# Splitting the first routed tile's weights while rows are sent, and gathering tiles 0 and 1 from SyncE

**Profile.** How to read it: one execution, slowest core, us unless ns; L and a number is a source line. 1 busy time by engine, 2 the same in 40 slices (tenths; PEclk the granted TensorE clock), 3 DMA queues, 4 the chain that set the end, 5 groups by cost and what they waited for, 6 DMA issues and landing times.

```text
span 969.4 us, 16079 instructions
## 1 busy us (share of the span) xinstructions
PE 916.2 (95%) x6037; PEld 832.0 (86%) x6037; DVE 534.4 (55%) x929; ACT 490.0 (51%) x797; POOL 234.7 (24%) x135
## 2 busy tenths in 40 slices
PE   6899998999999999999999999981899999999995
PEld 3778776888888888889999999971899999999995
DVE  4754446322232233225566766654777777777772
ACT  4533234322242233225555555522788888888882
POOL 2100003030010000001113333323044444444443
PEclk9899999999999999999999999985899999999998
DMA  7210004979232002005456566305688888888862
GB/s 254 75 40 1 1 1 134 250 181 264 66 126 91 0 18 70 0 0 169 138 160 186 178 195 181 125 28 158 216 231 228 231 231 233 231 232 235 229 177 33
DMA packets 55552, 135.60 MB, mean 140 GB/s; under 512 B 8680, under 2 KB 25832, under 8 KB 55502
## 3 DMA queue, kind: packets, MB, share of 16 engines
q1 hardware_dynamic: 42878, 107.21, 36.6%
q0 software_dynamic: 12352, 27.43, 12.8%
q10 hardware_dynamic: 272, 0.26, 0.1%
HBM read 105.10 MB, written 29.79 MB: 139 GB/s over the span
## 4 chain that ended last, share of the span: by engine, by line
PE 88%; DVE 4%; DMA 3%; ACT 2%; issue 1%; POOL 1%; POOLq 0%; SPq 0%; ACTq 0%; DVEq 0%
PE bank L1153 27%; PE bank L1155 26%; PE bank L1154 26%; PE bank L1517 1%; DMA out<-big 1%; DMA big<-routed_x 1%; PE bank L1282 1%; PE bank L1454 1%; PE bank L1192 1%; PE bank L1435 1%; DMA routed_x<-rows,small 1%; PE bank L1363 1%; DVE w_lo L624 1%; PE bank L1220 1%; PE bank L1200 1%
## 5 line engine op out<-in xcount | busy, mean ns | idle before, releaser
L1153 PE MATMUL bank<-act_hi,w_hi 128*128 128x256 f32 (+2 forms) x912 | 294.6, 323 | 3.9 <-DVE act_lo L989 2.1
L1155 PE MATMUL bank<-act_hi,w_lo 128*128 128x256 f32 (+2 forms) x912 | 288.1, 316 | 0.0
L1154 PE MATMUL bank<-act_lo,w_hi 128*128 128x256 f32 (+2 forms) x912 | 288.0, 316 | 0.0
L630 DVE SCALAR_TENSOR_TENSOR h_lo<-bank,h_hi 128x512 fp32r<-128x512 f32 x192 | 132.3, 690 | 276.4 <-ACT h_hi L367 276.3
L367 ACT ACTIVATE h_hi<-bank 128x512 fp32r<-128x512 f32 x192 | 114.4, 597 | 330.1 <-PE bank L1155 267.5
L1153 PEld LDWEIGHTS bank<-act_hi,w_hi 128*128 128x128 f32 x912 | 176.2, 193 | 16.9 <-DVE act_lo L989 2.5
L1155 PEld LDWEIGHTS bank<-act_hi,w_lo 128*128 128x128 f32 x912 | 176.1, 193 | 10.5
L1154 PEld LDWEIGHTS bank<-act_lo,w_hi 128*128 128x128 f32 x912 | 176.4, 193 | 10.1
L1153 PE MATMUL bank<-h_hi,w_hi 128*128 128x512 f32 (+1 forms) x512 | 179.4, 350 | 2.7 <-DVE h_lo L630 2.7
L1154 PE MATMUL bank<-h_lo,w_hi 128*128 128x512 f32 (+1 forms) x512 | 173.0, 338 | 0.0
L1155 PE MATMUL bank<-h_hi,w_lo 128*128 128x512 f32 (+1 forms) x512 | 173.0, 338 | 0.0
(11 more groups left out here) (161 smaller groups left out, 948.8 us busy)
## 6 DMA issues: line engine op xcount, KB each, us to landing
raw<-in_w_moe SPq DMA_DIRECT2D x92, 512.0 KB, 4.8
raw<-in_w_ex SPq DMA_DIRECT2D x64, 512.0 KB, 4.1
routed_x<-rows POOLq DMA_DIRECT2D x2, 8385.0 KB, 44.1
raw<-in_w_sh SPq DMA_DIRECT2D x12, 512.0 KB, 4.1
big<-routed_x SPq DMA_DIRECT2D x22, 258.0 KB, 4.0
big<-in_moe_b SPq DMA_DIRECT2D x23, 128.0 KB, 5.3
big<-in_cond_w SPq DMA_DIRECT2D x8, 260.0 KB, 4.1
big<-in_xT SPq DMA_DIRECT2D x4, 512.0 KB, 5.1
```

The lines of the kernel that those rows point to most:

```text
L630: dve.scalar_tensor_tensor(h_lo[:, u % RING, :], bank[u % RING][:, :], 0.0, h_hi[:, u % RING, :].bitcast(F32), ALU.max, ALU.subtract).then ...
L1153: pe.matmul(out, a_hi, b_hi, start=start, stop=False, skip_group_check=True)
L1154: pe.matmul(out, a_hi, b_lo, start=False, stop=False, skip_group_check=True)
L1155: return pe.matmul(out, a_lo, b_hi, start=False, stop=stop, skip_group_check=True)
```

**Starting point.**

| what | value |
|---|---|
| time, median of 3 runs | 971.53 us (970.32 to 971.61) |
| the profiled execution's own time, and its span | 971.21 us, 969.4 us |
| TensorE busy, granted clock over the span | 916.2 us (95%), 0.967 |
| VectorE, ScalarE, GpSimd busy | 534.4, 490.0, 234.7 us |
| last send to `routed_x`: start, time to its end in the chain | 664.47, 6.96 us |
| TensorE's waits from 676 us on: for gathers; for `act_lo` | 19.0 us in 3 waits; 2.1 us in 1 |
| gathers of tiles 0 and 1 issued (ScalarE; SyncE) | 672.46; 672.24 |
| VectorE: split of a quarter (mean of 118); low half of a tile's tokens | 1.26 us; 0.69 us |
| turns of tiles 7, 8 and 9 in the chain | 755.87, 767.82, 779.77 |

**Reference program.**

```python
def _L1_ffn_ref(x, Wr, W1, b1, W2, b2):     # x: 8 x 256 tokens of 256
    logits = jnp.einsum('bsh,eh->bse', x, Wr)
    probs = jax.nn.softmax(logits, axis=-1)
    top_v, top_i = jax.lax.top_k(probs, K)              # K = 2 of E = 8
    top_v = top_v / jnp.sum(top_v, axis=-1, keepdims=True)
    out = jnp.zeros_like(x)
    for e in range(E):
        w_e = jnp.sum(jnp.where(top_i == e, top_v, 0.0), axis=-1)
        h = jnp.einsum('bsh,mh->bsm', x, W1[e]) + b1[e]
        h = jax.nn.gelu(h, approximate=False)
        y = jnp.einsum('bsm,hm->bsh', h, W2[e]) + b2[e]
        out = out + y * w_e[..., None]
    return out
```

**Modification.** ScalarE no longer waits for the table of rows and the last send before it loads the Gelu table and splits tile 0's weights, and it splits all four quarters there; VectorE likewise takes all four low halves ahead of tile 0's tokens. The gather of tile 0 goes from ScalarE's queue to SyncE's, ahead of that of tile 1.

```diff
@@ SyncE
             sp.wait_ge(tiles_done, 1)
             for par in range(2):
                 sp.wait_ge(sent[par], 16 * ROUTED * BATCHES // 2)
+            load_tokens(sp, 0, 0)
             load_tokens(sp, 1, 1)
             for t in range(1, XT):
                 load_tile(t, t, None)
@@ ScalarE
-            act.wait_ge(tiles_done, 1)
-            for par in range(2):
-                act.wait_ge(sent[par], 16 * ROUTED * BATCHES // 2)
-            load_tokens(act, 0, 0)
             act.activation(gl_m, gl_m, ACT.Gelu)
-            for q in range(2):
+            for q in range(QUARTERS):
                 split_hi(W_MO, 0, q)
...
             tokens_hi(0, 0)
-            for q in range(2, QUARTERS):
-                split_hi(W_MO, 0, q)
@@ VectorE
-            for q in range(2):
+            for q in range(QUARTERS):
                 split_lo(W_MO, 0, q)
...
             tokens_lo(0, 0)
-            for q in range(2, QUARTERS):
-                split_lo(W_MO, 0, q)
```

**Forecast.** It took a serial chain to bound the hand-over and TensorE to be the limit from the first routed tile on; 0.8 + 0.6 + 0.6 = 2.0 us off 971.53 gave about 969.5 us, range 968.0 to 971.0.

**Outcome.** Change in run time: -0.2%.

The changed kernel takes 968.11 us (median of 14 runs, 966.21 to 969.34). The kernel before, run beside it, takes 969.78 us (14 runs, 968.65 to 971.61): 1.67 us less, ratio 0.998, 95% interval 0.9972 to 0.9989. The 971.53 us shown ahead of the prediction was the median of three of those runs.

What follows compares the result with a forecast made beforehand.

Steps and rivals of the forecast that it cites:

- First step: Before the first routed product: weights and table load fall into the wait for the sends, freeing VectorE; 0.8 us off.
- Second step: Tile 0's gather, moved to SyncE, lands after 3.0 us instead of 3.5, so the turn comes about 0.6 us earlier.
- Third step: At the third turn, GpSimd's bias product moves away from VectorE's split, so tile 2's gather comes earlier; 0.6 us off.
- The way to a slower time: Tile 1's weights share DMA engines with the gathers, tile 0's lands 3 us later, giving 972.6 us; slower had chance 0.08.

Runs made afterwards that it cites:

- the early splits alone: Kernel before with Gelu table and tile 0's weight splits moved ahead of the tokens, tile 0's gather left on ScalarE's queue: 969.07 us, ratio 1.0001.
- the queue move alone: Kernel before with only tile 0's gather moved from ScalarE's to SyncE's queue, ahead of tile 1's: 967.96 us, ratio 0.9982.
- the early table alone: Kernel before with one line moved, the Gelu table load put ahead of ScalarE's waits: 969.89 us, ratio 1.0005.
- the six kernels without a gain: Kernel before; with early splits, early table, later bias product, or queue move with ScalarE busy; changed kernel gathering tile 1 first: ratios 0.9995 to 1.0005.
- the first four experiments: Queue move, early splits, early table and later bias product, each alone against the kernel before (median 969.24 us): ratios 0.9982, 1.0001, 1.0005, 1.0003.

**Why the prediction was right or wrong.**

**The main cause.** The gain of 1.67 us comes from taking tile 0's gather off ScalarE's queue. That edit alone gave 967.96 against 969.24 us, ratio 0.9982 (0.9971 to 0.9992), within noise the same as the whole change's 0.998, while the early splits alone gave 1.0001 (0.9989 to 1.0013). How the move pays is read from the traces. The first routed product waits for two chains: the tokens (gather, turn, split) and the weights (ScalarE's table load and high halves, VectorE's low halves). The gather on ScalarE's queue stood in both: it held the table load until 1.5 us after the sends, and its tokens landed 3.5 us after their issue instead of 2.7. Moving it shortens both, and the first product comes 13.1 us after the last send instead of 14.6 to 14.8. With either chain made long again no gain shows: the gather moved but ScalarE kept busy for 1.4 us gave ratio 0.9995 (0.9986 to 1.0004); the whole change with tile 0 gathered after tile 1 gave 1.0 (0.999 to 1.001). In those two the first product came at 14.3 us.

**First step: VectorE freed by the early splits, 0.8 us. This one failed in its cause.** In the trace the size was right, turn to first product fell from 3.25 to 2.53 us. But the queue move alone, without an early split, already brought the first product to 13.12 us after the last send, and the whole change to 13.02. The early splits with the gather left on ScalarE gave no gain that shows (at most 1.1 us, so the 0.8 is not ruled out by that run alone). The prediction read the wait for VectorE and did not look a step further back, to ScalarE's own gather issue ahead of its table load.

**Second step: the turn 0.6 us earlier, since SyncE's gather lands sooner.** The direction was right and the term too small. The rows of the kernel before give 0.7 rather than 0.6: SyncE's gather was issued 0.2 us sooner than ScalarE's and landed 0.5 us faster. The turn came 10.49 us after the last send instead of 11.55 in the two traces, 1.06 us; against the 11.20 of a second trace with the old queues, where only GpSimd's bias product was held back, 0.7 us. The Trainium skill, page "DMA: Bandwidth & Descriptors", section "Issuing engines are not separate DMA queues", says that issuing from several engines saves only the issuing time, "usually small relative to the DMA itself". The trace does not bear out that it is small here: the address load and the issue took 1.5 us of ScalarE beside a gather of 2.7 to 3.5 us.

**Third step: GpSimd's bias product leaves VectorE's split before the third turn (that of tile 2), 0.6 us. This one failed.** With the bias product held later and nothing else changed, the split fell from 1.98 to 1.22 us and the gather of tile 2 was issued 0.7 us earlier, as forecast, but the kernel took 969.61 against 969.24 us, ratio 1.0003 (0.9994 to 1.0013), so at most 0.6 us and probably none. In that trace TensorE reached the third turn without waiting, as its granted clock rose only 5.4 us after the first product. The 1.74 us of idle time on which the step stood was that of one execution. That this is what most executions do is argued from one trace, not shown. Nor is it shown what the undisturbed split (1.25 us with the change) is worth behind an earlier first product, where TensorE still waited 0.65 us at the third turn.

**The sum and its base.** The three terms made 2.0 us against 1.67 measured, and that they came so near is partly luck: the head (turn and first product) was forecast at 1.4 and moved the first product by 1.6 to 1.8 us, in part for another reason than the one given, and the third term is not shown to be worth anything. The base failed as well: 971.53 was the median of three runs, and 14 runs give 969.78. That is why the time came out 1.4 us under the 969.5 forecast.

**The way to a slower time,** tile 1's weights delaying tile 0's gather by 3 us, did not come about (by its own terms it made 972.5, not 972.6). The weights were requested 2.3 us after the gather and landed 7.2 us after their issue in the median instead of 4.8, but the gather took 2.71 us instead of 3.5.

**What stays open.** The early splits alone and the early table alone brought the first product to 13.6 to 13.7 us after the last send, a microsecond earlier than before, with no gain that shows (at most 1.1 and 0.8 us). So the first product's time alone does not account for the gain. The third turn goes with the measured times better: it came 27.3 to 27.4 us after the last send with the queue move and with the whole change, and 28.6 to 30.9 us after it in the six kernels without a gain, and from there to the end all eight traces take 273.2 to 274.3 us. One reason for the late third turn is seen in each of the two: with the early splits the bias product met another split (1.84 us), and with the early table the clock rose late, 6.1 us after the first product. Whether these account for all of it wasn't tried.

The clock is also a rival for part of the gain itself. Counted from the last send, it rose after 16.4 us in the trace of the changed kernel and 16.7 in that of the queue move, but after 19.5 to 20.1 in five of the six without a gain (16.6 with the early splits), and 3 us of that are worth an estimated 1.3 us of TensorE's work (worked out at the end). Whether the earlier gather brings the clock up sooner, or these executions happened to have it sooner, isn't shown. Over all runs the mean granted clock of the span was 0.969 for the changed kernel (14 runs) and 0.969 for the kernel before (the 35 runs taken with the first four experiments), so the change's median does not look like the clock's doing; for the queue move alone it was 0.970, and a part of its gain may be the clock's.

**What to carry to other kernels.**

When two chains meet at one wait and nearly tie, the profile names only the one that ended last; work out the slack of the other before pricing an edit, and look for the instruction that stands in both. A DMA issue with a row number read at run time cost ScalarE the address load and the issue, here 1.5 us, so at a hand-over try it on a queue with nothing else to do. A gain of 0.2% read from one execution's idle time needs a second execution, and a base of more than three runs.

**What the runs showed of the hardware.**

TensorE's granted clock fell to 0.50 (1.2 GHz) while it was nearly idle in the hand-over, and rose to 1.00 (2.4 GHz) 3.0 us after the first routed product with the early splits alone and 6.1 us after it with the early table alone, with the same products in the same order. In 2 us it starts 11 matmuls at the low clock and 19 at the high one, so 3 us of difference are worth an estimated 1.3 us of its work (8/19 of 3 us), not much less than the whole change.

In these traces GpSimd's bias product and VectorE's split of a quarter held each other up, whichever came second: the split took 1.98 us when it started 0.14 us after the product, against 1.22 alone, and with the queue move alone the product, started 0.42 us after a split of 1.23 us, took 1.71 us instead of 1.04. The two pairs, from the kernel before and from the queue move alone:

```profile
687.36 1.04 POOL L1128 TENSOR_TENSOR big<-big 128x512 f32<-128x512 f32 x1 [9.82 <-DMA big<-in_moe_b]
687.50 1.98 DVE L624 TENSOR_TENSOR w_lo<-raw,w_hi 128x1024 fp32r<-128x1024 f32 x1 [0.26 <-ACT w_hi L361]
...
685.60 1.23 DVE L624 TENSOR_TENSOR w_lo<-raw,w_hi 128x1024 fp32r<-128x1024 f32 x1 [0.26 <-ACT w_hi L362]
686.02 1.71 POOL L1128 TENSOR_TENSOR big<-big 128x512 f32<-128x512 f32 x1 [10.37 <-DMA big<-in_moe_b]
```

The Trainium skill, page "SBUF — State Buffer", section "SBUF: two separate sides", says that the one that starts first has their shared port pair for its whole instruction and the other is blocked; the trace agrees in both directions.
